# A two-layer graph network with attention: the query rows stored by run of equal targets, loaded as blocks and spread over the edges by a 0/1 matrix

### What is the reference?

```python
x = layernorm(x + conv_net(x, ..., src, dst, edge_type))      # 2 layers, 4 bases, 8 edge types
x = layernorm(x + attention_net(x, (src, dst), ...))

# conv_net, each of 2 layers:
msg = T[etype, src] * norm                 # T = h @ W_r of the edge's type
h = relu(batchnorm(segment_sum(msg, dst) + h @ self_loop))

# attention_net:
Q, K, V = x @ Wq, x @ Wk, x @ Wv
score = clip(sum_e(Q[dst] * K[src]) / 4, -5, 5)              # for each edge and head
alpha = exp(score) / segment_sum(exp(score), dst)[dst]
h = segment_sum(V[src] * alpha, dst) @ Wo + bo
h = batchnorm(x + h); h = batchnorm(h + relu(h @ W1 + b1) @ W2 + b2)
```

### What was edited?

`q` is stored with one row for each run of equal targets, in the order of the runs, and scaled by 1/4 at the eviction. For this `finish_conv` keeps `picks` for four groups, turns it on TensorE, and multiplies `x1` by the turned matrix in place of the plain turn, so that the columns of `x1T` are runs; ScalarE copies the four tiles one after the other at offsets read into registers, the later over the overlap of the earlier. The group's `q` goes to HBM as one store of 512 rows at the row of the group's first run; such stores overlap and each waits for the one before it. VectorE takes over the scaling to `x1` from ScalarE. In `attend_edges` the sync engine loads a tile's block of 128 rows of `q` with a plain transfer, TensorE turns `same` and multiplies it with the block, and ScalarE evicts the product as the rows of `q` by edge. The gather of `q` goes; the gather of `x1` stays. The products with the exponentials are made by pair of tiles, the exponentials are written into `val` at once, and the two clips are one instruction. The small set-up of the offsets is in `place_edges`.

```diff
+RUN_ROWS = EDGES + GROUP + P
+SPREAD = GROUP + P
...
+            nc.vector.tensor_copy(win_i[:, 1, :], runs_below[:, :])
+            nc.vector.tensor_scalar(win_i[:, 2, :], runs_below[:, :], runs_below[:, 0:1], None, ALU.subtract)
...
+LAG = 3
...
 def attend_edges(nc, c, q, x1, src, table):
...
     ph = Phase(nc, "att")
...
+    qw, qe, sameT = ph.sb2("qw", [P, UT, D], n=U), ph.sb2("qe", [P, UT, D]), ph.sb2("sameT", [P, UT, P])
...
+    turn_ps, sum_ps, q_ps = ph.ps("turn_ps", [P, UT, P]), ph.ps("sum_ps", [P, UT, 256]), ph.ps("q_ps", [P, UT, D])
...
     with nc.Block() as block:
         @block.gpsimd
         def _(pool):
             def body(at):
                 if s := at(0):
-                    pool.wait_ge(qk_set, after(s, U))
+                    pool.wait_ge(x_turned, after(s, U))
                     pool.wait_ge(idx_set, after(s))
                     pool.sem_inc(pace, 1)
                     for u in range(UT):
-                        for into, rows, idx in ((qg, q, dsti4), (xg, x1, src4)):
-                            pool.indirect_dma_start(out=into[s.h][:, u, :], out_offset=None, in_=rows,
-                                                    in_offset=bass.IndirectOffsetOnAxis(ap=idx[s.h][:, u:u + 1], axis=0))\
-                                .then_inc(gathered[s.h], 16)
+                        pool.indirect_dma_start(out=xg[s.h][:, u, :], out_offset=None, in_=x1,
+                                                in_offset=bass.IndirectOffsetOnAxis(ap=src4[s.h][:, u:u + 1], axis=0))\
+                            .then_inc(gathered[s.h], 16)
...
         @block.vector
         def _(dve):
...
+            nc.vector.memset(c.att_row[:, :, :], 0).then_inc(val_clear, 1)
...
-            dve.wait_ge(val_clear, 1)
+            dve.wait_ge(val_clear, 2)
+            rows = c.base_i[0:1, :].rearrange("o (i u) -> o i u", u=UT)
+            for u in range(UT):
+                nc.vector.tensor_scalar(c.att_row[:, 0:STEPS, u], rows[:, :, u], float(-u * P), None, ALU.add)
+            nc.vector.tensor_copy(c.att_row[:, LAG:, UT:], rows).then_inc(rows_set, 1)
...
             def body(at):
                 if s := at(0):
                     t = bass.ds(tile_columns(s), UT)
-                    wait_indices_used(dve, gathered, s, loads)
-                    nc.vector.tensor_copy(src4[s.h][:, :], src[:, t])
-                    nc.vector.tensor_copy(dsti4[s.h][:, :], c.dst_row[:, t]).then_inc(idx_set, 1)
+                    wait_indices_used(dve, gathered, s, UT)
+                    nc.vector.tensor_copy(src4[s.h][:, :], src[:, t]).then_inc(idx_set, 1)
                 if s := at(3):
...
                     dve.wait_ge(kv_set, after(s))
-                    nc.vector.tensor_tensor(qk[:, :, :], qg[s.h][:, :, :], slot(kv_ps, s)[:, :, 0:D], ALU.mult)\
+                    dve.wait_ge(q_set, after(s))
+                    nc.vector.tensor_tensor(qk[:, :, :], slot(qe, s)[:, :, :], slot(kv_ps, s)[:, :, 0:D], ALU.mult)\
                         .then_inc(qk_set, 1)
                     dve.wait_ge(qk_set, after(s))
                     nc.vector.tensor_reduce(slot(score, s)[:, :, :], qk[:, :, :].rearrange("p u (h e) -> p u h e", e=HD),
                                             X, ALU.add).then_inc(dots_set, 1)
                     dve.wait_ge(dots_set, after(s))
-                    nc.vector.tensor_scalar(slot(score, s)[:, :, :], slot(score, s)[:, :, :], 1.0 / HD ** 0.5, 5.0,
-                                            ALU.mult, ALU.min).then_inc(low_set, 1)
-                    dve.wait_ge(low_set, after(s))
-                    nc.vector.tensor_scalar(slot(score, s)[:, :, :], slot(score, s)[:, :, :], -5.0, None, ALU.max)\
+                    nc.vector.tensor_scalar(slot(score, s)[:, :, :], slot(score, s)[:, :, :], 5.0, -5.0, ALU.min, ALU.max)\
                         .then_inc(score_set, 1)
-                if s := at(2):
+                if s := at(1):
                     match_slots(nc, c, dve, s, same, summed, same_set)
                 if s := at(3):
                     dve.wait_ge(exp_set, after(s))
                     for pair in range(2):
                         dve.wait_ge(carried, after_pair(s, pair))
                         a, b = PAIRS[pair][0], PAIRS[pair][1] + 1
-                        nc.vector.tensor_copy(slot(val, s)[0:EDGES_T, a:b, D:], slot(ex, s)[0:EDGES_T, a:b, :])
-                        for u in PAIRS[pair]:
-                            nc.vector.tensor_tensor(slot(val, s)[0:EDGES_T, u, 0:D].rearrange("p (h e) -> p h e", e=HD),
-                                                    slot(kv_ps, s)[0:EDGES_T, u, D:].rearrange("p (h e) -> p h e", e=HD),
-                                                    bc(slot(ex, s)[0:EDGES_T, u, :], HD), ALU.mult).then_inc(val_set, 1)
+                        v = slot(val, s)[0:EDGES_T, a:b, :]
+                        nc.vector.tensor_tensor(v[:, :, 0:D].rearrange("p u (h e) -> p u h e", e=HD),
+                                                slot(kv_ps, s)[0:EDGES_T, a:b, D:].rearrange("p u (h e) -> p u h e", e=HD),
+                                                bc(v[:, :, D:], HD), ALU.mult).then_inc(val_set, 2)
...
         @block.scalar
         def _(act):
...
-            act.wait_ge(val_clear, 1)
+            act.wait_ge(val_clear, 2)
...
             def body(at):
-                for u in range(UT):
-                    if u == 1:
-                        if s := at(3):
-                            carry_out(nc, act, s, 0, val, out, sum_ps, CNT, summed, stored, carried, out_set)
-                        if s := at(2):
-                            act.wait_ge(val_set, after_tile(s, UT - 1, 2))
-                            act.wait_ge(score_set, after(s))
-                            nc.scalar.activation(slot(ex, s)[:, :, :], slot(score, s)[:, :, :], ACT.Exp)\
-                                .then_inc(exp_set, 1)
-                    if u == 2:
-                        if s := at(0):
-                            act.wait_ge(kv_set, after(s, 2))
-                            act.wait_ge(x_turned, after(s))
-                            nc.scalar.copy(slot(xT, s)[:, :, :], xT_ps[:, :, :]).then_inc(xT_set, 1)
-                    if u == 3:
-                        if s := at(3):
-                            carry_out(nc, act, s, 1, val, out, sum_ps, CNT, summed, stored, carried, out_set)
+                if s := at(3):
+                    carry_out(nc, act, s, 0, val, out, sum_ps, CNT, summed, stored, carried, out_set)
+                if s := at(2):
+                    act.wait_ge(qk_set, after(s, 2))
+                    act.wait_ge(q_mul, after(s))
+                    nc.scalar.copy(slot(qe, s)[:, :, :], q_ps[:, :, :]).then_inc(q_set, 1)
+                if s := at(0):
+                    act.wait_ge(kv_set, after(s, 2))
+                    act.wait_ge(x_turned, after(s))
+                    nc.scalar.copy(slot(xT, s)[:, :, :], turn_ps[:, :, :]).then_inc(xT_set, 1)
+                if s := at(3):
+                    carry_out(nc, act, s, 1, val, out, sum_ps, CNT, summed, stored, carried, out_set)
+                if s := at(1):
+                    act.wait_ge(q_mul, after(s, 2))
+                    act.wait_ge(same_turned, after(s))
+                    nc.scalar.copy(slot(sameT, s)[:, :, :], turn_ps[:, :, :]).then_inc(sameT_set, 1)
+                if s := at(2):
+                    act.wait_ge(carried, after_pair(s, 1))
+                    act.wait_ge(score_set, after(s))
+                    nc.scalar.activation(slot(val, s)[0:EDGES_T, :, D:], slot(score, s)[0:EDGES_T, :, :], ACT.Exp)\
+                        .then_inc(exp_set, 1)
...
         @block.tensor
         def _(pe):
...
             def body(at):
+                if s := at(2):
+                    pe.wait_ge(q_in[s.h], landed(s, UT))
+                    pe.wait_ge(q_set, after(s, 1))
+                    pe.wait_ge(sameT_set, after(s))
+                    for u in range(UT):
+                        last = nc.tensor.matmul(q_ps[:, u, :], slot(sameT, s)[0:EDGES_T, u, :], qw[s.h][0:EDGES_T, u, :],
+                                                start=True, stop=True)
+                    last.then_inc(q_mul, 1)
                 for u in range(UT):
                     if s := at(3):
                         sum_tile(nc, pe, s, u, same, val, sum_ps, CNT, same_set, val_set, out_set, summed)
@@ -1081,16 +1104,47 @@
                             kv.then_inc(kv_set, 1)
                     if s := at(0):
                         if u == 2:
-                            pe.wait_ge(xT_set, after(s, 1))
-                            pe.wait_ge(gathered[s.h], landed(s, loads))
+                            pe.wait_ge(sameT_set, after(s, 2))
+                            pe.wait_ge(gathered[s.h], landed(s, UT))
                             for v in range(UT):
-                                last = nc.tensor.transpose(xT_ps[:, v, :], xg[s.h][:, v, :], c.ident[:, :])
```

(166 more changed lines are left out.)

38 lines of the change are left out of this document (21 added, 17 removed).

### What does the profiler show before the change?

How to read it: one execution, slowest core, us unless ns; L and a number is a source line. 1 busy time by engine, 2 the same in 40 slices (tenths; PEclk the granted TensorE clock), 3 DMA queues, 4 the chain that set the end, 5 groups by cost and what they waited for, 6 DMA issues and landing times. The chain is left out here.

```text
span 4047.1 us, 88006 instructions
## 1 busy us (share of the span) xinstructions
PE 3210.6 (79%) x15737; PEld 2284.6 (56%) x15761; DVE 2748.1 (68%) x10593; ACT 1978.8 (49%) x5168; POOL 1815.4 (45%) x2001
## 2 busy tenths in 40 slices
PE   1899997999899997888855555555554999899899
PEld 1555555888555555877744444444443777544476
DVE  5899996888799996777733333333333777677677
ACT  0566664666566665888842222222222333343388
POOL 0777772222577773222227777777775111000000
PEclk8999998999999998999977666667666999999999
DMA  1455555777333335888842222222222788544499
GB/s 30 92 102 103 103 103 134 223 223 224 96 103 103 103 103 162 263 258 256 261 141 78 78 79 79 78 78 79 79 79 70 224 234 234 169 153 153 149 376 363
DMA packets 601895, 608.60 MB, mean 150 GB/s; under 512 B 89856, under 2 KB 462853, under 8 KB 601830
## 3 DMA queue, kind: packets, MB, share of 16 engines
q1 hardware_dynamic: 518662, 398.91, 31.6%
q0 software_dynamic: 83168, 208.99, 20.5%
HBM read 371.00 MB, written 237.16 MB: 150 GB/s over the span
## 5 line engine op out<-in xcount | busy, mean ns | idle before, releaser
L881 PE MATMUL conv_mul_ps<-bases,conv_xT 128*128 128x512 f32 x1584 | 832.5, 608 | 28.2 <-DVE conv_val L812 18.4
L914 PEld LDWEIGHTS conv_sum_ps<-conv_val,conv_same 128*128 128x128 f32 x1584 | 300.0, 190 | 378.6 <-issue 369.2
L1087 PE MATMUL att_xT_ps<-ident,att_xg 128*128 128x128 f32 x396 | 104.5, 416 | 479.9 <-DMA att_xg<-x,att_src 479.9
L782 POOL DMA_INDIRECT conv_xg<-in_x,conv_src x396 | 398.0, 1005 | 156.7 <-issue 116.0
L855 ACT ACTIVATE conv_part<-conv_mul_ps,conv_coe 128x128 f32<-128x128 f32 x792 | 293.7, 371 | 346.4 <-PE conv_mul_ps L881 275.4
L812 DVE SCALAR_TENSOR_TENSOR conv_part<-conv_mul_ps,conv_coe,conv_part 127x128 f32<-127x128 f32 x1584 | 443.7, 340 | 21.7 <-ACT conv_part L855 18.3
L1031 DVE COPY att_val<-att_ex 127x16 f32<-127x16 f32 x198 | 37.0, 187 | 610.9 <-ACT att_val L924 605.2
L990 POOL DMA_INDIRECT att_xg<-x,att_src x396 | 396.6, 1002 | 120.7 <-issue 120.1
L990 POOL DMA_INDIRECT att_qg<-q,att_dsti x396 | 373.7, 944 | 167.9 <-issue 118.6
L782 POOL DMA_INDIRECT conv_xg<-h,conv_src x396 | 381.5, 963 | 144.8 <-issue 112.7
L1087 PEld LDWEIGHTS att_xT_ps<-ident,att_xg 128*128 128x128 f32 x396 | 68.1, 209 | 517.6 <-issue 401.3
(11 more groups left out here) (285 smaller groups left out, 7373.2 us busy)
## 6 DMA issues: line engine op xcount, KB each, us to landing
node_ag<-sums SPq DMA_DIRECT2D x400, 68.5 KB
proj_ag<-att SPq DMA_DIRECT2D x400, 68.0 KB
sums<-conv_out SPq DMA_DIRECT2D x396, 68.5 KB
att<-att_out SPq DMA_DIRECT2D x396, 68.0 KB
h<-node_hs SPq DMA_DIRECT2D x100, 256.0 KB, 2.2
node_ht<-h POOLq DMA_DIRECT2D x100, 256.0 KB
node_ag<-sums SPq DMA_DIRECT2D x400, 64.0 KB, 2.8
q<-node_qs SPq DMA_DIRECT2D x100, 256.0 KB, 4.3
```

Of the source, the lines that this page charges most:

```text
L782: pool.indirect_dma_start(out=xg[s.h][:, u, :], out_offset=None, in_=nodes, in_offset=bass.IndirectOffsetOnAxis(ap=src4[s.h][:, u:u + 1], ...
L881: nc.tensor.matmul(mul_ps[u][:, :, :].rearrange("p b d -> p (b d)"), slot(xT, s)[:, u, :], basis, start=True, stop=True).then_inc(mul, 1)
L914: nc.tensor.matmul(sum_ps[:, u, 0:width], same[s.h][:, u, :], slot(val, s)[:, u, :], start=True, stop=True)\
L1087: last = nc.tensor.transpose(xT_ps[:, v, :], xg[s.h][:, v, :], c.ident[:, :])
```

### What were the times without the change?

| | us |
|---|---|
| time, median of 3 runs (lowest to highest) | 4058.47 (4050.08 to 4061.54) |
| the profiled execution: its own time, its span | 4048.74, 4047.1 |
| PE busy (TensorE matmul) | 3210.6 (79%) |
| DVE busy (VectorE) | 2748.1 (68%) |
| ACT busy (ScalarE) | 1978.8 (49%) |
| POOL busy (GpSimd) | 1815.4 (45%) |

### What happened to the run time?

Faster: a run takes 9.3% less time than it did.

The kernel after takes 3676.82 us (median of 4 runs, 3676.01 to 3678.34) where the one before takes 4054.71 us (4 runs): a ratio of 0.907, 95% interval 0.906 to 0.9081, or 378 us less. The profiled execution has a span of 3674.8 us, 372.3 us less than before.

A forecast was written before the change was run, and what follows sets the result against it. The prediction took the attention as bound by GpSimd's indirect transfers, with TensorE setting the pace after the change. It summed 4058 - 325 (attention) + 105 (`finish_conv`) + 5 (set-up) = 3843 us, range 3740 to 3945.

The forecast's parts named there:

- its price (8 transfers, 10.1 us a step): Attention before: GpSimd's 8 indirect transfers a step, 0.95 us plus 0.31 us of issue each, bound it at about 10.1 us.
- the new step was put at 6.9 us: Attention after: 5.4 us of TensorE work plus 1.5 us of waits, 6.9 us a step in place of 10.2.
- the attention's gain was put at 325 us: Attention: a step of 6.9 us for 10.2, over 99 steps, gains 325 us.
- TensorE's work, 5.4 us: Attention step at full clock: two turns 1.2, spread of q 1.0, sums 1.1, keys with values 2.1 us.
- waits, 1.5 us: Attention: turned 0/1 matrix and rows of x1 share one PSUM buffer, so TensorE waits for evictions, allowed 1.5 us a step.
- That TensorE would set the new pace: Attention: with transfers halved to about 5 us a step on GpSimd, TensorE sets the pace.
- That the clock would rise: Attention: TensorE's granted clock rises from 0.69, as the conv stretch with a busy TensorE was granted 1.00.
- The rival: Attention: clock stays low, about 11.5 us a step, 130 us more than before, time about 4300 us; chance of slower 0.05.
- That finish_conv would cost 105 us: `finish_conv`: a group goes from 5.05 us to 6.1 us, over 100 groups 105 us more.
- ScalarE to get back what it gave to VectorE: `finish_conv`: ScalarE loses 1.65 us a group but regains it in single-tile copies, copies of turned picks and register loads.
- The stores of `q` that wait for each other: `finish_conv`: stores of q waiting for each other add some time to a group; no separate size given.
- That the set-up would cost 5 us: Set-up of the change: costs about 5 us once.

### Why the prediction had the direction right and the gain too small

**The main cause.** The kernel before spent its attention on GpSimd's 8 indirect transfers a step, each 0.95 us and 0.30 us of issue, 10.17 us a step. The change leaves 4 of them and loads the other blocks with plain transfers of the sync engine; the step falls to 5.75 us, and 99 steps are 432.7 us shorter in the traces. With four indirect transfers a step put back on GpSimd in place of the block loads, and all other work of the new kernel kept, the time went from 3676.82 to 4111.57 us and the step to 10.09 us. With the new attention over the old `finish_conv` the time was 3620.42 us, 431.5 us under the kernel before. The prediction named this cause and its price (8 transfers, 10.1 us a step) rightly.

The Trainium skill, in "Perfetto Trace Analysis", section "DMA Instruction — SWDGE (GPSIMD)", says that such a row ends when the last descriptor is written, not when the data has moved. The trace agrees: at the start of the attention the fourth transfer's row ends at 2164.42 us, and the first turn, which has waited 21.09 us for these rows, starts at 2166.12. In "DMA: Bandwidth & Descriptors", section "SWDGE vs HWDGE vs iDMA", the Trainium skill says that descriptors of the sync engine are made by hardware, with a faster setup. Here the sync engine issued four loads of the same size in 1.93 us, where GpSimd takes 5.0.

**The step that failed: the new step was put at 6.9 us, and it is 5.75.** By this step the attention's gain was put at 325 us and came out at 432.7, and these 108 us are the largest part of the 166 us between the forecast 3843 us and the measured 3676.82. The 6.9 us were a sum of TensorE's work, 5.4 us, and of waits, 1.5 us. Both terms were mis-sized. For the work the prediction took, or scaled by columns, the lengths of whole rows of the timeline, and these overlap. A product of four tiles, 8 matmul instructions, is given 1.04 to 1.13 us, but the next instruction starts 0.96 us after it; a turn is given 0.59 us and the next starts after 0.44; the pairs of a sum and a product with Wk and Wv were counted as four times 0.8 us (3.2) and come round every 0.67 us (2.7). With the last turn at its row's 0.65 us, as a wait follows it, the work from start to start is about 4.7 us; the busy time of the stage, in which rows are counted to their ends, gives a little more (85% of 5.71 us is 4.9). The waits were 0.82 us for the eviction of the turned 0/1 matrix and under 0.2 for that of x, 1.0 in place of 1.5. The Trainium skill, in "Perfetto Trace Analysis", section "Summary: the profiler window per engine type", says that a TensorE row runs from the start of the prefetch to an estimated end. This case agrees that the ends are not those of the work: the product's row is given 1.13 us, and the next instruction starts 0.96 us after it.

**That TensorE would set the new pace** was right, but by little. With the product of the 0/1 matrix and the block made twice the time rose to 3762.46 us, by 86 us, and the step grew by 0.80 of the 0.93 us that were added. With the turn of the 0/1 matrix, the product and both their evictions left out it fell to 3658.06 us, by 19 us only, at 5.58 us a step. There GpSimd's 4 transfers of 1.25 us are 5.0 us, and the indices come about 0.6 us after it is free. That this chain is what stands right behind TensorE is a reading of that trace, in which the granted clock was lower too (0.95), and no run tried it. With the index copy one step earlier and the rest of the new kernel as it was, the wait for the indices stayed (61.1 us in 400) and the time was 3670.48 us, 6 us less, so in the kernel after that wait is a symptom.

**That the clock would rise** was right: 0.69 before, 1.00 after in the attention. It is not the cause of the gain. Eight more products a step in the kernel before raised the granted clock of the stage from 0.68 to 0.84 and left the time at 4051.86 us against 4051.93. The rival, that the low level would stay and the kernel be slower, did not come: TensorE was busy 85% of the stage in place of 53%. At which clock the new work would have cost what stays an estimate, as no run held the clock low with GpSimd relieved.

**That finish_conv would cost 105 us** was too high by 37 to 49 us. It cost 67.8 us by the traces and 56 us by the runs (3676.82 against 3620.42 with the old stage). The direction was right. TensorE is given a turn and a full product in place of a plain turn, and its busy time a group rose by 0.70 us (83% of 4.89 us before, 86% of 5.57 after), as the group did, by 0.68; that this is the reason was not tried by a run. The prediction counted 1.04 us, whole rows again; from start to start the added product takes 0.89, and where the other 0.2 us went is open. It also expected ScalarE to get back what it gave to VectorE. It did not: ScalarE was busy 84% of the stage before and 62% after. The stores of `q` that wait for each other were feared too. A median store lands 3.0 us after its issue, and 5.57 us lie between two of them, so by these numbers the one before has landed; that they cost nothing was not tested by a run.

**That the set-up would cost 5 us** was wrong in a small way: the first addition of `finish_conv` starts at 1581.3 us after and at 1581.6 before. The seams between stages gave another 7 us.

### What carries over to other kernels?

Find the queue that issues: a GpSimd that is busy 76% of a stage, with 0.30 us of issue in front of every row, is full, and the cheapest gain is to take whole transfers off it, at 1.25 us each. When the pace passes to TensorE, size its work from start to start in the timeline, not by the length of its rows, which here made it 15% too long. When one limit is removed, ask for the next one by name, and test it: here taking the whole spread of q over the edges off TensorE gave 19 us, though its product, the turn and the wait for the eviction make up over 2 us of the step.

### What did the runs show that was not expected?

The granted clock bought nothing while another engine held the step. It was 0.68 in the kernel before, 0.84 there with eight more products a step, and 0.77 in the new kernel with the transfers put back, and the steps are 10.17, 10.15 and 10.09 us. In all three TensorE stands still for 3.9 to 4.8 us a step before the turn of the gathered rows, and the turn behind this wait is given 1.08 or 1.09 us, where it takes 0.60 in the kernel after:

```profile
2402.17 1.09 PE L1087 MATMUL att_xT_ps<-ident,att_xg 128*128 128x128 f32 x4 [4.80 <-DMA att_xg<-x,att_src]
```

```profile
2408.34 1.09 PE L1089 MATMUL att_xT_ps<-ident,att_xg 128*128 128x128 f32 x4 [3.85 <-DMA att_xg<-x,att_src]
```

```profile
2403.78 1.08 PE L1111 MATMUL att_turn_ps<-ident,att_xg 128*128 128x128 f32 x4 [4.53 <-DMA att_xg<-x,att_src]
```

A wait of 0.9 us in front of GpSimd's first transfer of every step, put down to VectorE's index copy, stayed when that copy was made a step sooner.
